# State-space loop of a decoder: the swapped product of B on GpSimd, B's two parts to TensorE unsummed, the sine in SBUF

## The chip, the cores and the metric

The kernel runs on one core of one Trainium2 chip. The metric is the device time of one execution, in microseconds (us). The core's engines are named as in the profile: PE is TensorE (PEld its weight loads), DVE is VectorE, ACT is ScalarE, POOL is GpSimd, SP is the engine whose queue issues the DMAs.

## What is computed

The program is a whole decoder of two layers for a batch of B = 16 sequences of T = 56 positions and 256 channels. The change touches one sublayer, the attention-like mixer of the second layer, a state-space model with 64 heads. Its inputs B and C (64 state channels each, after a root-mean-square norm) get a bias for each head and are then turned by an angle that grows with the cumulated time step of the head. In short:

```
angle[b,t,h,s] = cumsum_t(dt[b,t,h]) * freq[h,s]
Brot = (B  + bias_B[h])  * cos(angle) + (B' + bias_B'[h]) * sin(angle)
Crot = (C  + bias_C[h])  * cos(angle) + (C' + bias_C'[h]) * sin(angle)
G[b,h,u,t] = sum_s Brot[b,u,h,s] * Crot[b,t,h,s]
M[b,h,u,t] = G * decay[b,h,u..t]            (zero for t < u)
y[b,t,h,:] = sum_u M[b,h,u,t] * (dt*x)[b,u,h,:]
```

B' and C' are B and C with the two channels of each pair swapped; the sign of the swap is folded into the frequency. The sine takes its argument in turns, reduced to the nearest whole turn.

## The kernel before

Everything is float32. Heads are taken two at a time: step k of the loop handles heads 2k and 2k+1, so there are NP2 = 32 steps. In a step a tile is 128 partitions (2 heads x 64 channels) by BT = 896 columns (16 x 56). Each engine has its own program, in a fixed written order, and they meet by semaphores. There is no scheduler: the order in the code is the order on the engine. In step k:

- **SP** loads the cumulated time of the two heads, broadcast to all partitions, into one of three buffers of frac (ssm_load_time), and the decay row into ab (ssm_load). It runs some steps ahead.
- **ScalarE** runs, in this order: ssm_cosine(k+1) (|frac| into fold, then the cosine into PSUM banks 6 and 7), every second step ssm_copy_y(k-2) (four small copies of y out of PSUM), ssm_sine(k+1) (the sine into PSUM banks 0 and 1), ssm_turns(k+3) (the time times the frequency, and its rounding, three passes).
- **VectorE** runs ssm_products(k): four products of the form (B or C plus bias) times cosine or sine, lines 1611 and 1614 (cosine, of B and C) and 1616 and 1617 (sine, of B' and C'), into the four planes of rt. Then ssm_scan(k), two scans that build the decay matrix, and ssm_decay(k-1), the product of G in PSUM with it, into mt. Each of these instructions has one operand in PSUM and one in SBUF; for the scans that is a copy of the identity in PSUM bank 5.
- **GpSimd** runs ssm_rotate(k), two additions: line 530 adds the two products of B into rb, line 532 those of C into rc. Then ssm_fraction(k+2), line 524, the angle minus its rounding. Four times in the loop it also copies a chunk of inputs into uh (ssm_inputs, line 544, two copies).
- **TensorE** runs ssm_mix(k), line 891: for each of 16 sequences and each of two heads one small matmul, 64 rows by 64 columns of the array, into PSUM banks 2 and 3. Then ssm_y(k-1), line 903, eight matmuls of the decayed G of step k-1 with the inputs.

A float32 matmul appears in the trace as two records, so the 32 matmuls of ssm_mix are 64 records. rt and the cosine are held once; rb, rc, dec and mt twice. The loop ends with the copy of the last y, after which VectorE gates it.

Ahead of this sublayer GpSimd clears padding: memsets of dtc, rb, mt and uh (lines 514 to 517), then one small operation on fcol (line 520). VectorE waits for that (line 1562) before it goes on with the sublayer's layer norm.

## Time and profile before

| | us |
|---|---|
| median of 3 runs | 1315.14 (1311.89 to 1315.83) |
| the profiled execution, its own time | 1315.32 |
| its span from the first to the last instruction | 1313.5 |
| the loop, from VectorE's first product to the end of TensorE's last y | 330.8 to 573.4 |

Times within the span are counted from its start. The profiled execution's own time is 1.8 us more than its span, which is what lies around it. The loop is 242.6 us of the span. A duration in a row is that of an instruction from start to end; on VectorE and GpSimd the next instruction starts up to 0.08 us before the end of the last, so a step is best counted from start to start.

### The profile page before, as it was taken

How to read it: one execution, taken by the hardware profiler on the slowest of the kernel's cores; microseconds unless marked ns; L12 is line 12 of the kernel's file. 1: busy time of each engine (PE TensorE's matmuls, PEld its weight loads, DVE VectorE, ACT ScalarE, POOL GpSimd, SP SyncE). 2: the span in 40 equal slices, each digit the busy share in tenths (PEclk: the TensorE clock that was granted, in tenths of full speed). 3: DMA queues.
4: the chain of work that ended last, by engine and by line, in shares of the span. 5: the costliest groups of instructions: out<-in, count | busy, mean ns of one | idle time of the engine just before them, and what ended most of it. 6: DMA issues, size and time to landing. Idle time of an engine off the chain costs nothing.

```text
span 1313.5 us, 18948 instructions
## 1 busy us (share of the span) xinstructions
PE 1107.3 (84%) x7248; PEld 620.8 (47%) x7248; DVE 889.3 (68%) x1242; ACT 580.8 (44%) x825; POOL 687.3 (52%) x407
## 2 busy tenths in 40 slices
PE   7877789778377777757999979999999999999881
PEld 3466445333377767753444424444444444444341
DVE  3443654364899999964556675777777777776347
ACT  4322311155688888721233235444455444445310
POOL 2000000201789898811466527888888888887600
PEclk9865889889555555558999978999999999999995
DMA  8000000030344545302111101000000000000000
GB/s 261 0 3 2 0 0 1 0 79 5 99 139 116 141 116 140 88 1 75 50 49 56 54 4 31 16 17 16 16 16 32 16 16 16 16 4 4 9 4 29
...
## 3 DMA queue, kind: packets, MB, share of 16 engines
...
## 4 chain that ended last, share of the span: by engine, by line
PE 48%; issue 23%; DVE 21%; POOL 5%; ACT 2%; DMA 1%; SPq 0%; DVEq 0%; POOLq 0%; ACTq 0%
PE PS L1047 10%; PE PS L1013 6%; PE PS L1030 5%; PE PS L1036 5%; PE PS L952 4%; PE PS L961 4%; PE PS L1058 3%; DVE dec L1626 2%; DVE cn L1758 2%; PE PS L972 2%; PE PS L1064 2%; DVE mt L1635 2%; DVE rt L1614 2%; DVE rt L1617 2%; DVE rmp L1734 1%
## 5 line engine op out<-in xcount | busy, mean ns | idle before, releaser
L1734 DVE TENSOR_REDUCE rmp<-PS 128x1 f32<-128x500 f32 x336 | 211.2, 675 | 99.4 <-PE PS L1013 99.1
L1404 ACT ACTIVATE pe<-PS 125x896 f32<-125x896 f32 x192 | 172.2, 916 | 217.1 <-PE PS L1036 213.6
L592 POOL TENSOR_TENSOR psm<-psm,pe 125x896 f32<-125x896 f32 x96 | 199.9, 2082 | 38.3 <-ACT pe L1404 33.3
L1047 PE MATMUL PS<-pe,kvr 125*64 125x448 f32 x768 | 165.3, 552 | 0.0
L588 POOL TENSOR_TENSOR psm<-pe 125x896 f32<-125x896 f32 x48 | 105.1, 2189 | 55.4 <-ACT pe L1404 30.0
L514 POOL MEMSET dtc<- 64x1024 f32 x1 | 0.9, 944 | 233.2 <-DVE xT L1558 233.2
L891 PE MATMUL PS<-rc,rb 64*64 64x56 f32 x2048 | 63.1, 312 | 68.8 <-POOL rc L532 68.8
L1013 PE MATMUL PS<-khi,qa 128*128 128x500 f16 x336 | 111.4, 390 | 5.3 <-DVE rmp L1734 2.4
L903 PE MATMUL PS<-uh,mt 128*128 128x32 f32 x512 | 115.6, 402 | 0.0
L903 PEld LDWEIGHTS PS<-uh,mt 128*128 128x128 f32 x512 | 111.5, 330 | 3.2
L615 POOL TENSOR_TENSOR cn<-cn 96x448 f32<-96x448 f32 x64 | 70.3, 1127 | 76.5 <-PE PS L972 56.2
L1698 DVE TENSOR_TENSOR cn<-PS,rqt 96x448 f32<-96x448 f32 x128 | 69.4, 611 | 57.1 <-PE PS L961 57.1
L1030 PE MATMUL PS<-qa,khi 128*125 128x448 f16 x384 | 105.9, 357 | 0.0
L1036 PE MATMUL PS<-qb,klo 65*125 65x448 f16 x384 | 105.7, 356 | 0.0
L524 POOL TENSOR_TENSOR frac<-frac,sq 128x896 f32<-128x896 f32 x32 | 67.6, 2114 | 59.8 <-ACT sq L1287 59.8
L891 PEld LDWEIGHTS PS<-rc,rb 64*64 64x64 f32 x2048 | 58.5, 220 | 72.9 <-DVE mt L1635 45.8
L530 POOL TENSOR_TENSOR rb<-rt 128x896 f32<-128x896 f32 x32 | 66.8, 2088 | 40.4 <-DVE rt L1616 40.1
L1047 PEld LDWEIGHTS PS<-pe,kvr 125*64 125x64 f32 x768 | 46.6, 136 | 69.7 <-issue 67.6
L1013 PEld LDWEIGHTS PS<-khi,qa 128*128 128x128 f16 x336 | 27.9, 97 | 97.7 <-DVE rmp L1734 61.6
L532 POOL TENSOR_TENSOR rc<-rt 128x896 f32<-128x896 f32 x32 | 66.7, 2085 | 0.0
L1626 DVE TENSOR_TENSOR_SCAN dec<-ab,PS 128x448 f32<-128x448 f32 x64 | 65.8, 1070 | 0.0
L1030 PEld LDWEIGHTS PS<-qa,khi 128*125 128x125 f16 x384 | 52.1, 138 | 26.8 <-issue 3.6
...
## 6 DMA issues: line engine op xcount, KB each, us to landing
...
```

The costliest lines, as they stand in the source:

```text
L588: g.tensor_tensor(psm[:, k, :, :], tile[0], tile[1], ALU.add).then_inc(c_pa, 1)
L592: g.tensor_tensor(psm[:, k, :, :], psm[:, k, :, :], tile[nth], ALU.add).then_inc(c_pa, 1)
L615: ins = g.tensor_tensor(rot[:, hf, r, :], rp4[:, hf, 2 * r, :], rp4[:, hf, 2 * r + 1, :], ALU.add)
L891: mm = pe.matmul(PS[64 * b2:64 * b2 + 64, 2 + h2, i * T:(i + 1) * T], rb[rows, k % 2, b * T:b * T + TP], rc[rows, k % 2, b * T:(b + 1) * T ...
L903: mm = pe.matmul(PS[:, 4, at:at + 4 * HD], mt[:, k % 2, 2 * i:2 * i + 2, :].rearrange("p h t -> p (h t)"), uh[:, k // CHUNK % 2, i, k % CH ...
L1013: pe.matmul(PS[:, row_bank(b, n), 0:S // 3], qa[:, b, :, :].rearrange("p h t -> p (h t)")[:, k * P:(k + 1) * P], khi[:, b % 3, j * (S // 3 ...
L1030: pe.matmul(PS[0:KP, 2 * (j % 2) + hf, 0:NT], khi[:, b % 3, keys], queries[:, hf * NT:(hf + 1) * NT], start=True, stop=False)
L1036: mm = pe.matmul(PS[0:KP, 2 * (j % 2) + hf, 0:NT], klo[:, b % 3, keys], qb2[:, b % 2, hf * NT:(hf + 1) * NT], start=False, stop=True)
L1047: mm = pe.matmul(PS[DC * hf:DC * hf + DC, 4, 0:NT], kvr[:, b % 3, j, :], pe3[:, j % TILES, hf, :], start=j == 0, stop=j == KT - 1)
L1404: act.activation(pe3[:, j % TILES, :, :], PS[0:KP, 2 * (j % 2):2 * (j % 2) + 2, 0:NT], ACT.Exp).then_inc(c_ex, 1)
L1626: ins = v.tensor_tensor_scan(dec[:, k % 2, cut], ab[:, k % 2, cut], eye_t, 0.0, ALU.mult, ALU.add)
L1734: v.tensor_reduce(rmp[:, n // QB, n % QB:n % QB + 1], PS[:, (6 if b == 0 else 5) + n % 2, 0:S // 3], AX, ALU.max).then_inc(c_mr, 1)
```

## The change

It does six things in the loop, and one outside it.

- The sine is written by ScalarE over its own argument in SBUF (frac), where it went to PSUM banks 0 and 1. frac gets a fourth buffer, and its loads wait for the readers of the sine.
- VectorE no longer makes the product of B' with the sine. Three products are left. The one of C' with the sine now has both tensor operands, bcn and frac, in SBUF.
- GpSimd makes the product of B' with the sine, in place in the second part of a new tile rtb. The bias is added ahead of it: in odd steps by GpSimd itself (a tensor_scalar, with a wait for its own result), in even steps by ScalarE (ssm_shift_b).
- GpSimd no longer adds the two products of B.
- TensorE takes both parts of B as weights and sums in PSUM: 64 matmuls for a step where there were 32.
- Waits change with it: a new part of B waits for the mix of two steps ago, TensorE for m_cr (cosine products), m_tb and m_rc.
- Outside: the memset of rb (128x1808) becomes one of rtb (128x3616).

The core of the diff:

```diff
-        rt = sb("rt", [P, 4, BT], where=p4)
-        rb = sb("rb", [P, 2, BT + 8], where=p4)
+        rtb = sb("rtb", [P, 2, 2, BT + 8], where=p4)
+        rtc = sb("rtc", [P, 2, BT], where=p4)
...
-                if k >= 3:
-                    sp.wait_ge(m_sin, k - 2)
+                if k >= 4:
+                    sp.wait_ge(m_tc, k - 3)
+                    sp.wait_ge(m_tb, k - 3)
...
-            g.memset(rb[:], 0.0).then_inc(s_c4, 1)
+            g.memset(rtb[:], 0.0).then_inc(s_c4, 1)
...
             def ssm_rotate(k):
                 if k >= 2:
                     g.wait_ge(m_g, k - 1)
-                g.wait_ge(m_tb, k + 1)
-                g.tensor_tensor(rb[:, k % 2, 0:BT], rt[:, 0, :], rt[:, 1, :], ALU.add).then_inc(m_rb, 1)
+                g.wait_ge(m_sin, k + 1)
+                shifted = rtb[:, k % 2, 1, 0:BT]
+                if k % 2:
+                    own.step(g.tensor_scalar(shifted, bcn[:, 1, :], bias[:, 1, k:k + 1], None, ALU.add))
+                else:
+                    g.wait_ge(m_bb, k // 2 + 1)
+                g.wait_ge(m_sin, k + 1)
+                g.tensor_tensor(shifted, shifted, frac[:, k % 4, :], ALU.mult).then_inc(m_tb, 1)
                 g.wait_ge(m_tc, k + 1)
-                g.tensor_tensor(rc[:, k % 2, :], rt[:, 2, :], rt[:, 3, :], ALU.add).then_inc(m_rc, 1)
+                g.tensor_tensor(rc[:, k % 2, :], rtc[:, 0, :], rtc[:, 1, :], ALU.add).then_inc(m_rc, 1)
...
-                pe.wait_ge(m_rb, k + 1)
+                pe.wait_ge(m_cr, k + 1)
+                pe.wait_ge(m_tb, k + 1)
                 pe.wait_ge(m_rc, k + 1)
                 for b in range(B):
                     i, b2 = b // 2, b % 2
-                    for h2 in range(2):
-                        rows = slice(64 * h2, 64 * h2 + 64)
-                        mm = pe.matmul(PS[64 * b2:64 * b2 + 64, 2 + h2, i * T:(i + 1) * T], rb[rows, k % 2, b * T:b * T + TP],
-                                       rc[rows, k % 2, b * T:(b + 1) * T], start=True, stop=True)
+                    for part in range(2):
+                        for h2 in range(2):
+                            rows = slice(64 * h2, 64 * h2 + 64)
+                            mm = pe.matmul(PS[64 * b2:64 * b2 + 64, 2 + h2, i * T:(i + 1) * T],
+                                           rtb[rows, k % 2, part, b * T:b * T + TP],
+                                           rc[rows, k % 2, b * T:(b + 1) * T], start=part == 0, stop=part == 1)
...
             def ssm_sine(k):
 
-                if k >= 1:
-                    act.wait_ge(m_tc, k)
-                halves = frac[:, k % 3, :].rearrange("p (s n) -> p s n", s=2)
-                act.activation(sin_t, halves, ACT.Sin, scale=TWO_PI).then_inc(m_sin, 1)
+                act.wait_ge(m_cos, k + 1)
+                act.activation(frac[:, k % 4, :], frac[:, k % 4, :], ACT.Sin, scale=TWO_PI).then_inc(m_sin, 1)
+
+            def ssm_shift_b(k):
+
+                if k >= 2:
+                    act.wait_ge(m_g, k - 1)
+                act.activation(rtb[:, k % 2, 1, 0:BT], bcn[:, 1, :], ACT.Identity, bias=bias[:, 1, k:k + 1]).then_inc(m_bb, 1)
...
                 if k + 1 < NP2:
                     ssm_sine(k + 1)
+                if k % 2 and k + 1 < NP2:
+                    ssm_shift_b(k + 1)
                 if k + 3 < NP2:
                     ssm_turns(k + 3)
...
                 v.wait_ge(m_cos, k + 1)
-                if k >= 1:
-                    v.wait_ge(m_rb, k)
+                if k >= 2:
+                    v.wait_ge(m_g, k - 1)
                 v.scalar_tensor_tensor(halves[0], halves[4], bias[:, 0, k:k + 1], cos_t, ALU.add, ALU.mult)
                 if k >= 1:
                     v.wait_ge(m_rc, k)
                 v.scalar_tensor_tensor(halves[2], halves[6], bias[:, 2, k:k + 1], cos_t, ALU.add, ALU.mult).then_inc(m_cr, 1)
                 v.wait_ge(m_sin, k + 1)
-                v.scalar_tensor_tensor(halves[1], halves[5], bias[:, 1, k:k + 1], sin_t, ALU.add, ALU.mult).then_inc(m_tb, 1)
-                v.scalar_tensor_tensor(halves[3], halves[7], bias[:, 3, k:k + 1], sin_t, ALU.add, ALU.mult).then_inc(m_tc, 1)
+                v.scalar_tensor_tensor(rtc[:, 1, :], bcn[:, 3, :], bias[:, 3, k:k + 1], frac[:, k % 4, :], ALU.add, ALU.mult).then_inc(m_tc, 1)
```

The code is easier to follow by the order of instructions. On GpSimd, two steps in the middle of the loop (k = 3 and 4) stand so before; a row has its line, the operation, output<-inputs and the semaphores that it waits for:

```order
L530 TENSOR_TENSOR rb<-rt 128x896 [waits ssm_tb,ssm_g]
L532 TENSOR_TENSOR rc<-rt 128x896 [waits ssm_tc]
L524 TENSOR_TENSOR frac<-frac,sq 128x896 [waits ssm_turns]
L530 TENSOR_TENSOR rb<-rt 128x896 [waits ssm_tb,ssm_g]
L532 TENSOR_TENSOR rc<-rt 128x896 [waits ssm_tc]
L524 TENSOR_TENSOR frac<-frac,sq 128x896 [waits ssm_turns]
```

And so after (the lines are those of the changed kernel, a dozen or so higher):

```order
L534 TENSOR_SCALAR rtb<-bcn,bias 128x896 [waits ssm_sin,ssm_g]
L538 TENSOR_TENSOR rtb<-rtb,frac 128x896 [waits ssm_sin,gpsimd_own]
L540 TENSOR_TENSOR rc<-rtc 128x896 [waits ssm_tc]
L526 TENSOR_TENSOR frac<-frac,sq 128x896 [waits ssm_turns]
L538 TENSOR_TENSOR rtb<-rtb,frac 128x896 [waits ssm_shiftedB,ssm_sin,ssm_g]
L540 TENSOR_TENSOR rc<-rtc 128x896 [waits ssm_tc]
L526 TENSOR_TENSOR frac<-frac,sq 128x896 [waits ssm_turns]
```

The addition into rb has gone, and the product with frac, the sine, stands in its place; in the odd step a tensor_scalar stands ahead of it. The addition into rc still waits for VectorE (ssm_tc).

On VectorE, one step (k = 3) before, its products, its scans and the decay of step 2:

```order
L1611 SCALAR_TENSOR_TENSOR rt<-bcn,bias,PS 128x896 [waits ssm_rotB,ssm_cos]
L1614 SCALAR_TENSOR_TENSOR rt<-bcn,bias,PS 128x896 [waits ssm_rotC]
L1616 SCALAR_TENSOR_TENSOR rt<-bcn,bias,PS 128x896 [waits ssm_sin]
L1617 SCALAR_TENSOR_TENSOR rt<-bcn,bias,PS 128x896
L1626 SCALAR_TENSOR_TENSOR dec<-ab,PS 128x448 [waits ssm_mt,ssm_a_bcast_1]
L1626 SCALAR_TENSOR_TENSOR dec<-ab,PS 128x448
L1635 TENSOR_TENSOR mt<-PS,dec 128x2x8x56 [waits ssm_g,ssm_y,ssm_scan]
```

And after:

```order
L1630 SCALAR_TENSOR_TENSOR rtb<-bcn,bias,PS 128x896 [waits ssm_g,ssm_cos]
L1633 SCALAR_TENSOR_TENSOR rtc<-bcn,bias,PS 128x896 [waits ssm_rotC]
L1635 SCALAR_TENSOR_TENSOR rtc<-bcn,bias,frac 128x896 [waits ssm_sin]
L1644 SCALAR_TENSOR_TENSOR dec<-ab,PS 128x448 [waits ssm_mt,ssm_a_bcast_1]
L1644 SCALAR_TENSOR_TENSOR dec<-ab,PS 128x448
L1653 TENSOR_TENSOR mt<-PS,dec 128x2x8x56 [waits ssm_g,ssm_y,ssm_scan]
```

One product has gone. The third row's inputs are now bcn and frac, both in SBUF, where it read a sine in PSUM; and it is the only instruction of the step without PS among its inputs.

## Rows read from the trace of the kernel before

**Rows 1.** The page: clock granted to TensorE in 40 slices; the mix's group.
```profile
PEclk9865889889555555558999978999999999999995
...
L891 PE MATMUL PS<-rc,rb 64*64 64x56 f32 x2048 | 63.1, 312 | 68.8 <-POOL rc L532 68.8
```

**Rows 2.** Busy time of each engine over the whole loop.
```profile
core 0: us, PE busy (x) PEld busy (x) DVE busy (x) ACT busy (x) POOL busy (x), PEclk, DMA share, GB/s
330.80:573.40 242.60, 176.57 (x2560) 169.91 (x2560) 230.80 (x224) 185.30 (x242) 202.46 (x102) 0.50 0.41 114
```

**Rows 3.** VectorE in order of time, one step: start, duration (us), instruction.
```profile
491.06 1.07 DVE L1635 TENSOR_TENSOR mt<-PS,dec 128x896 f32<-128x896 f32 x1
492.04 1.14 DVE L1611 SCALAR_TENSOR_TENSOR rt<-bcn,bias,PS 128x896 f32<-128x896 f32 x1
493.10 1.14 DVE L1614 SCALAR_TENSOR_TENSOR rt<-bcn,bias,PS 128x896 f32<-128x896 f32 x1
494.15 1.14 DVE L1616 SCALAR_TENSOR_TENSOR rt<-bcn,bias,PS 128x896 f32<-128x896 f32 x1
...
496.27 2.06 DVE L1626 TENSOR_TENSOR_SCAN dec<-ab,PS 128x448 f32<-128x448 f32 x2
498.25 1.07 DVE L1635 TENSOR_TENSOR mt<-PS,dec 128x896 f32<-128x896 f32 x1
```

**Rows 4.** GpSimd in order of time, the same step.
```profile
492.33 2.12 POOL L524 TENSOR_TENSOR frac<-frac,sq 128x896 f32<-128x896 f32 x1
495.44 2.10 POOL L530 TENSOR_TENSOR rb<-rt 128x896 f32<-128x896 f32 x1 [0.99 <-DVE rt L1616]
497.49 2.09 POOL L532 TENSOR_TENSOR rc<-rt 128x896 f32<-128x896 f32 x1
```

**Rows 5.** ScalarE in order of time, a copy of y and a pass over frac.
```profile
490.90 1.07 ACT L1314 COPY ua<-PS 64x128 f32<-64x128 f32 x4 [1.13 <-PE PS L903]
...
495.80 0.93 ACT L1294 ACTIVATE fold<-frac 128x896 f32<-128x896 f32 x1
```

**Rows 6.** TensorE in order of time, the same step.
```profile
492.52 1.97 PE L891 MATMUL PS<-rc,rb 64*64 64x56 f32 x64 [1.65 <-POOL rc L532]
494.42 3.62 PE L903 MATMUL PS<-uh,mt 128*128 128x32 f32 x16
```

**Rows 7.** Who waited for whom in the loop: us in total, times, longest.
```profile
POOL rb L530 <- DVE rt L1616: 40.1, 28, 13.3
...
DVE rt L1614 <- POOL rc L532: 2.8, 5, 0.8
```

**Rows 8.** A later stage: VectorE and GpSimd together in order of time.
```profile
925.55 2.08 POOL L592 TENSOR_TENSOR psm<-psm,pe 125x896 f32<-125x896 f32 x1
...
925.91 2.21 DVE L1758 TENSOR_TENSOR cn<-cx,rden 128x448 f32<-128x448 f32 x1
...
927.60 2.46 POOL L588 TENSOR_TENSOR psm<-pe 125x896 f32<-125x896 f32 x1
```

**Rows 9.** Groups on VectorE by shape, and all instructions of line 1758.
```profile
L1758 DVE TENSOR_TENSOR cn<-cx,rden x16: 624/2194/2291, 840.1 to 1245.0; 128x448 f32<-128x448 f32 x16
...
L1552 DVE TENSOR_TENSOR acc<-acc,wgu 128x448 f32<-128x448 f32 x14 | 8.7, 624 | 0.5
```

**Rows 10.** Groups on GpSimd by shape: a copy and a one-column operation.
```profile
L544 POOL COPY uh<-ua 64x1024 f32<-64x1024 f32 x8 | 8.3, 1034 | 0.5
...
L515 POOL MEMSET rb<- 128x1808 f32 x1 | 1.6, 1602 | 0.0
...
L520 POOL TENSOR_SCALAR fcol<-fcol,sgn 128x32 f32<-128x32 f32 x1 | 0.4, 362 | 0.1
```

**Rows 11.** Before the loop, in order of time: VectorE's first instruction of the stage.
```profile
257.09 0.14 DVE L1563 TENSOR_SCALAR alog<-alog 64x1 f32<-64x1 f32 x1 [8.34 <-POOL fcol L520]
```

**Rows 12.** GpSimd's first and last additions of the loop, in order of time.
```profile
334.22 2.08 POOL L530 TENSOR_TENSOR rb<-rt 128x896 f32<-128x896 f32 x1 [13.33 <-DVE rt L1616]
...
562.16 2.08 POOL L532 TENSOR_TENSOR rc<-rt 128x896 f32<-128x896 f32 x1
```

More of the change, by code:

```diff
@@ L189, in decoder @@
         uh = sb("uh", [P, 2, PAIRS, CHUNK, 2, 2 * HD], where=p4)
-        frac = sb("frac", [P, 3, BT], where=p4)
+        frac = sb("frac", [P, 4, BT], where=p4)
         fold = sb("fold", [P, BT], where=p4)
-        rt = sb("rt", [P, 4, BT], where=p4)
-        rb = sb("rb", [P, 2, BT + 8], where=p4)
+        rtb = sb("rtb", [P, 2, 2, BT + 8], where=p4)
+        rtc = sb("rtc", [P, 2, BT], where=p4)
         rc = sb("rc", [P, 2, BT], where=p4)
@@ L198, in decoder @@
         yss = sb("yss", [P, PAIRS], where=p4)
-        bsq, bst = ([rt[:, k, n * NT:(n + 1) * NT] for n in range(2)] for k in (2, 3))
+        bsq, bst = ([rtb[:, k, n, 0:NT] for n in range(2)] for k in range(2))
         zx_banks = ((6, 7),) * 4 + ((2, 3), (4, 5)) * 2
-        dts = rt[0:NH, 0:2, :].rearrange("p s (k n) -> p (s k) n", k=2)
-        cos_t, sin_t = (PS[:, k:k + 2, 0:NT] for k in (6, 0))
+        dts = rtc[0:NH].rearrange("p s (k n) -> p (s k) n", k=2)
+        cos_t = PS[:, 6:8, 0:NT]
         eye_t = PS[:, 5, 0:NT]
         turn = sq[:].rearrange("p s c n -> p s (c n)")
-        gT = rt
+        gT = rtb[:].rearrange("p s k n -> p (s k) n")
         ysq = frac
@@ L304, in decoder @@
         d_ts = sem("ssm_time_stored")
-        m_cr, m_tb, m_tc, m_rb, m_rc, m_sc = (sem("ssm_" + n) for n in ("cos_read", "tb", "tc", "rotB", "rotC", "scan"))
+        m_bb, m_cr, m_tb, m_tc, m_rc, m_sc = (sem("ssm_" + n) for n in ("shiftedB", "cos_read", "tb", "tc", "rotC", "scan"))
         m_abc = [sem(f"ssm_a_bcast_{n}") for n in range(2)]
-        m_tbc = [sem(f"ssm_time_bcast_{n}") for n in range(3)]
+        m_tbc = [sem(f"ssm_time_bcast_{n}") for n in range(4)]
         m_g, m_mt, m_y, m_yc = (sem("ssm_" + n) for n in ("g", "mt", "y", "y_copied"))
@@ L371, in ssm_load_time @@
             def ssm_load_time(k):
-                if k >= 3:
-                    sp.wait_ge(m_sin, k - 2)
+                if k >= 4:
+                    sp.wait_ge(m_tc, k - 3)
+                    sp.wait_ge(m_tb, k - 3)
                 for h2 in range(2):
-                    sp.dma_start(frac[64 * h2:64 * h2 + 64, k % 3, :],
-                                 t_scr[2 * k + h2:2 * k + h2 + 1].broadcast_to((64, BT))).then_inc(m_tbc[k % 3], 16)
+                    sp.dma_start(frac[64 * h2:64 * h2 + 64, k % 4, :],
+                                 t_scr[2 * k + h2:2 * k + h2 + 1].broadcast_to((64, BT))).then_inc(m_tbc[k % 4], 16)
             sp.wait_ge(d_ts, 16)
-            for k in range(3):
+            for k in range(4):
                 ssm_load_time(k)
@@ L384, in _ @@
             ssm_load(1)
-            for k in range(3, NP2):
+            ssm_load(2)
+            for k in range(4, NP2):
                 ssm_load_time(k)
@@ L523, in ssm_fraction @@
                 g.wait_ge(m_tu, k + 1)
-                g.tensor_tensor(frac[:, k % 3, :], frac[:, k % 3, :], turn[:, k % 2, :], ALU.subtract).then_inc(m_fr, 1)
+                g.tensor_tensor(frac[:, k % 4, :], frac[:, k % 4, :], turn[:, k % 2, :], ALU.subtract).then_inc(m_fr, 1)
             def ssm_rotate(k):
@@ L1279, in ssm_turns @@
             def ssm_turns(k):
-                act.wait_ge(m_tbc[k % 3], 32 * (k // 3 + 1))
-                own.done(act.activation(frac[:, k % 3, :], frac[:, k % 3, :], ACT.Copy, scale=fcol[:, k:k + 1]))
+                act.wait_ge(m_tbc[k % 4], 32 * (k // 4 + 1))
+                own.done(act.activation(frac[:, k % 4, :], frac[:, k % 4, :], ACT.Copy, scale=fcol[:, k:k + 1]))
                 if k >= 2:
@@ L1285, in ssm_turns @@
                 own.wait()
-                own.step(act.activation(turn[:, k % 2, :], frac[:, k % 3, :], ACT.Copy, bias=ROUND))
+                own.step(act.activation(turn[:, k % 2, :], frac[:, k % 4, :], ACT.Copy, bias=ROUND))
                 act.activation(turn[:, k % 2, :], turn[:, k % 2, :], ACT.Copy, bias=-ROUND).then_inc(m_tu, 1)
@@ L1293, in ssm_cosine @@
                     act.wait_ge(m_cos, k)
-                own.step(act.activation(fold[:], frac[:, k % 3, :], ACT.Abs))
+                own.step(act.activation(fold[:], frac[:, k % 4, :], ACT.Abs))
                 if k >= 1:
@@ L1330, in _ @@
             ssm_sine(0)
+            ssm_shift_b(0)
             for k in range(NP2):
@@ L1605, in ssm_products @@
             def ssm_products(k):
-                halves = [t.rearrange("p (s n) -> p s n", s=2) for t in [rt[:, n, :] for n in range(4)] + [bcn[:, n, :] for n in range(4)]]
+                halves = [t.rearrange("p (s n) -> p s n", s=2) for t in [rtb[:, k % 2, 0, 0:BT], rtb[:, k % 2, 1, 0:BT], rtc[:, 0, :], rtc[:, 1, :]]
+                          + [bcn[:, n, :] for n in range(4)]]
                 v.wait_ge(m_cos, k + 1)
-                if k >= 1:
-                    v.wait_ge(m_rb, k)
+                if k >= 2:
+                    v.wait_ge(m_g, k - 1)
                 v.scalar_tensor_tensor(halves[0], halves[4], bias[:, 0, k:k + 1], cos_t, ALU.add, ALU.mult)
```

## The prediction, on record before the changed kernel ran

> **What bounds the kernel now.** I read first how busy the engines are in the stage that the change touches, the loop, 242.6 us from 330.8 to 573.4 us. VectorE is busy 230.8 us (95%), GpSimd 202.5, ScalarE 185.3 and TensorE 176.6 (73%), the last at a granted clock of 0.50, its lower level of 1.2 GHz [rows 2]. Then I read a step in order of time. VectorE's decay starts at 491.06 and again at 498.25, so a step is 7.19 us, and no row between has idle time. Start to start a product costs 1.06 us (493.10 to 494.15), four of them 4.23, the two scans 1.98, the decay 0.98: together 7.19 [rows 3]. GpSimd's three additions of 2.04 to 2.06 us fill 6.2, and it sits idle for 0.99 us until VectorE's product at line 1616 is there [rows 4]. TensorE's mix takes 1.97 us and y 3.62, then it waits 1.65 us for GpSimd [rows 6]. The waits of the whole loop agree: GpSimd waited 40.1 us for VectorE, VectorE 2.8 us for GpSimd [rows 7]. So VectorE bounds the step, GpSimd follows at a distance of 1 us, and work that goes over from one to the other is only a gain up to that 1 us.
>
> **The change, part by part.**
>
> VectorE loses one product: 1.06 us a step, which would make its own work 6.13 us. That is the whole offer, 32 x 1.06 = 34 us at most.
>
> GpSimd exchanges an addition for a multiplication of the same shape. No row has the multiplication with this shape; I take the additions' 2.05 us [rows 4], since the number of operands and columns is the same. In 16 odd steps it gets a tensor_scalar over 896 columns. Bounds: a plain copy of 1024 columns took 1.03 us [rows 10], so 0.9 us for 896 below; the two-input 2.08 us above [rows 4]. It reads one tile and a column, and the operation with a column at line 520 had 0.36 us for 32 columns [rows 10], so it has some more fixed cost than the copy, not a second stream. I take 1.15 us, and 0.05 for the wait for its own result: 16 x 1.2 = 19.2 us. Nothing on GpSimd hides that once its 1 us of idle time is gone. The Trainium skill (GPSIMD Engine Reference, section 4.1) puts one-input work roughly at line rate on this engine; by that the tensor_scalar would be some 0.9 us and the sum 4 us lower.
>
> The product that is left with the sine (C') now reads two tensors from SBUF. This is the point on which the forecast turns. In the loop before, VectorE has no such instruction beside GpSimd's [rows 3]. In a later stage it has one: line 1758, 448 columns, both inputs in SBUF. It starts at 925.91 while a GpSimd addition runs (925.55, 2.08 us), and takes 2.21 us: it ends at 928.12, 0.49 us after the end of that addition. The next GpSimd addition, 927.60, takes 2.46 us, 0.38 more than the 2.08 of its like [rows 8]. The same shape with two SBUF inputs takes 0.62 us where GpSimd is at rest (line 1552), and line 1758 has a median of 2.19 over 16, its shortest 0.62 [rows 9]. So such an instruction waits for the GpSimd instruction in flight to end, runs, and holds back the next one for its streaming time. The Trainium skill (SBUF — State Buffer, Who interferes with whom) says it so: a VectorE instruction with two SBUF inputs and a GpSimd one that reads SBUF exclude each other for a whole instruction, and the first to issue wins. The trace agrees, and its row also shows the waiting VectorE instruction let in between two GpSimd ones; by the rule alone either could be next, and the wait could be a second instruction long.
>
> What that costs here. The C' product comes 1.06 us after the cosine product of C, which waits for line 532 of the step before (rc). At that time GpSimd is 1.1 us into line 524 (ssm_fraction), so the product waits about 0.9 us for it, and then holds GpSimd back. For 448 columns that was 0.38 us; VectorE needs 1.07 us for 896 columns [rows 3] and 0.62 for 448 [rows 9], so 448 more cost 0.45, and the hold is 0.38 + 0.45, some 0.85 us. VectorE's own step becomes 6.13 + 0.9 = 7.0 us, below what GpSimd now has: 6.15 + 0.85 = 7.0 in even steps, 8.2 in odd ones. GpSimd is the new bound. The circle closes on it: the addition into rc, the fraction, the held start, the shift, the product, the next addition into rc.
>
> TensorE: 64 more records. The mix is 64 records in 1.97 us [rows 6], each 0.31 long [rows 1], so (1.97 - 0.31) / 63 = 26 ns apart; 128 make 1.97 + 64 x 0.026 = 3.65 us. Bounds: nothing (if the clock doubles), and 4.6 us (if a second pair on the same tile waits for the first, 0.04 us each). With y its round is 3.65 + 3.62 = 7.3, hidden under GpSimd's mean of 7.9 below. At the end of the loop it isn't hidden: the last mix costs 1.7 us more.
>
> ScalarE: 16 passes ssm_shift_b, each like line 1294's 0.93 us [rows 5]. It is hidden, but narrowly. In an odd step ScalarE copies y(k-2), which TensorE ends 7.3 us after the addition into rc (before: 5.6); then come the copy 1.07, the sine 0.9, the shift 0.95, so the product of the next even step can start 10.6 us after that addition; GpSimd comes to it after 11.1. What is late next, if the mix is over 0.5 us longer, is this chain. The sine no longer waits for m_tc, and needs nothing in exchange but its own cosine's end, under 0.1 us. The loads of frac: each waits for m_tb instead of m_sin, and lies behind the decay's load on SP; with the fourth buffer it lands a step ahead of ssm_turns, which itself is two steps ahead. I cost them at nothing; if one were late by 1 us, line 524 has over 2 us of margin.
>
> Outside: rb's memset took 1.60 us for 1808 columns [rows 10]; 3616 take 1.5 more. VectorE sat idle 8.34 us until line 520 behind it was done [rows 11], so all 1.5 us are on the path.
>
> The sum, on GpSimd's path. From its first addition, 334.22, to the end of the last, 564.24, are 230.0 us [rows 12]. Of it 64 additions and 30 fractions at 2.04 to 2.05 and four pairs of copies (2.1 a pair) are 200.6; the rest is idle. After: 200.6 + 19.2 (shifts) + 31 x 0.85 = 26.4 (holds) = 246.2, so 16.2 more. The first product needs the sine and its shift, not VectorE's product, and starts some 1.5 us earlier: -1.5. The last mix +1.7, the memset +1.5. Together +17.9 us on the profiled execution's own 1315.3 (its span of 1313.5 and 1.8 around it), which is 0.2 us from the median of the runs: **1333 us**.
>
> **The rivals.** *No hold:* the C' product runs beside GpSimd without cost (for: it is another operation than line 1758's; against: the same two operands from SBUF). GpSimd then needs 219.8 us, and TensorE's round of 7.3 bounds: from the third mix on 30 rounds, 0.11 longer than before each (+3.3), ahead of them one shift on GpSimd (+1.2), and the memset 1.5: 1321 us. *Faster:* no hold, and TensorE's fuller rounds bring its clock to 1.0, as it has in the stages after the loop [rows 1]. Then GpSimd's 219.8 bounds, 10.2 less than before: -10.2 - 1.5 - 3 (a third of the last mix and two y, 9.2 us [rows 6], at the higher clock) + 1.5 = -13.2, or 1302 us. It decides from the hold: with over 0.3 us a step there is no gain at any clock (14.7 + 3.2 - 26.4 + 31 x 0.27 = 0). Before, TensorE was at 0.50 throughout at 73% busy [rows 2]; it will be at over 90%. The Trainium skill (TensorE: Matmul & The Clock Gate, What's actually happening) has activity release the throttle, which speaks for this half of the rival. With the hold a faster clock gives only 2 to 4 us. *A dear shift:* the tensor_scalar costs as a two-input instruction, 0.93 more in 16 steps: 1348 us. *A slow mix:* the pair on one tile serialises beyond the bound above, 5.2 us for a mix; TensorE's round is 8.9 and bounds, 32 us more: 1365 us.
>
> **How the numbers follow.** Forecast 0.62 (its own range 1326 to 1342, with the shift from 0.9 to 1.4 us and the hold from 0.6 to 1.1), no hold 0.11, faster 0.06, dear shift 0.11, slow mix 0.05, something else 0.05. The range 1320 to 1350 holds the forecast, the dear shift and most of no hold. Within 0.3% of the median is 1311.2 to 1319.1 us, which is about what can be told from no change. Faster 0.07; the same 0.05, from the lower edge of no hold; slower 0.88.
>
> **What would show it.** The C' product with durations of about 2 us instead of 1.14, each ending about 1 us after a GpSimd instruction, and the next GpSimd one (line 534 or 538 of the changed kernel) near 2.9 us or, the shift, near 2.0; GpSimd over 95% busy in the loop; VectorE with waits for rc; a mix near 3.65 us; the steps in turn near 7 and 8.2 us. It is wrong if the product keeps 1.1 us, if the shift takes 2 us, or if TensorE waits for nobody.

## The result: 1358.9 us, 3.3% slower, and above the range

| | before | after |
|---|---|---|
| median of the runs | 1315.5 us (1311.9 to 1319.7) | 1358.9 us (1357.4 to 1359.2) |
| ratio, 95% interval | | 1.0326 [1.0294, 1.0358] |
| span of the profiled execution | 1313.5 us | 1355.2 us |
| start of VectorE's first product to start of the last copy of y | 330.9 to 573.4 us | 336.1 to 615.9 us |

The prediction was 1333 us with a range of 1320 to 1350 us. The direction was right, the size was not: +43 us where it had +18.

The page, for [rows 1]: the granted clock in 40 slices, and the mix's group.

```profile
PEclk9855999889676666657899997999999999999995
...
L901 PE MATMUL PS<-rc,rtb 64*64 64x56 f32 x4096 | 119.7, 306 | 81.5 <-POOL rc L540 72.9 <-issue 8.6
```

The busy time over the loop, for [rows 2]:

```profile
core 0: us, PE busy (x) PEld busy (x) DVE busy (x) ACT busy (x) POOL busy (x), PEclk, DMA share, GB/s
336.10:615.90 279.80, 200.75 (x4608) 193.82 (x4608) 220.86 (x192) 202.27 (x258) 265.38 (x118) 0.63 0.35 98
```

The loop takes 37.2 us more, and GpSimd is now the full engine: 265.4 of 279.8 us (95%), with VectorE at 79%. An odd step of GpSimd in order of time, for [rows 4] (line 540 is the addition into rc, 526 the fraction, 534 the shift, 538 the product of B'), then the start of the even one:

```profile
499.50 2.10 POOL L540 TENSOR_TENSOR rc<-rtc 128x896 f32<-128x896 f32 x1
501.54 2.12 POOL L526 TENSOR_TENSOR frac<-frac,sq 128x896 f32<-128x896 f32 x1
503.61 3.38 POOL L534 TENSOR_SCALAR rtb<-bcn,bias 128x896 f32<-128x896 f32 x1
507.08 2.09 POOL L538 TENSOR_TENSOR rtb<-rtb,frac 128x896 f32<-128x896 f32 x1
509.12 2.08 POOL L540 TENSOR_TENSOR rc<-rtc 128x896 f32<-128x896 f32 x1
...
511.15 2.11 POOL L526 TENSOR_TENSOR frac<-frac,sq 128x896 f32<-128x896 f32 x1
513.67 2.48 POOL L538 TENSOR_TENSOR rtb<-rtb,frac 128x896 f32<-128x896 f32 x1 [0.42 <-ACT rtb L1320]
516.10 2.10 POOL L540 TENSOR_TENSOR rc<-rtc 128x896 f32<-128x896 f32 x1
```

From one addition into rc to the next are 9.62 us in the odd step (499.50 to 509.12) and 6.98 in the even one (to 516.10). The prediction had 8.2 and 7.0: the odd step is where it went wrong, and the row that differs is the shift, 3.38 us for a predicted 2.0 with its hold. (The 0.42 us for which this even step's product waited for ScalarE's shift is the only such wait in the loop past its first step, and its hold is shorter by about as much; in the other even steps nothing waits, and the product, or the copy that stands ahead of it, takes the whole hold, 2.9 us for the product.) VectorE beside it, for [rows 3]:

```profile
501.63 1.15 DVE L1633 SCALAR_TENSOR_TENSOR rtc<-bcn,bias,PS 128x896 f32<-128x896 f32 x1 [0.99 <-POOL rc L540]
...
502.69 1.91 DVE L1635 SCALAR_TENSOR_TENSOR rtc<-bcn,bias,frac 128x896 f32<-128x896 f32 x1
...
504.52 2.05 DVE L1644 TENSOR_TENSOR_SCAN dec<-ab,PS 128x448 f32<-128x448 f32 x2
...
511.23 1.15 DVE L1633 SCALAR_TENSOR_TENSOR rtc<-bcn,bias,PS 128x896 f32<-128x896 f32 x1 [2.06 <-POOL rc L540]
```

The C' product (line 1635) issues at 502.69, while the fraction runs to 503.66, and ends at 504.60, 0.94 us after it; the shift that starts at 503.61 is held. That is the exclusion of the two engines as forecast from [rows 8]. All instructions of the two lines (least, median, most ns):

```profile
L534 POOL TENSOR_SCALAR rtb<-bcn,bias x16: 2515/3366/3381, 348.4 to 600.4; 128x896 f32<-128x896 f32 x16
```
```profile
L1635 DVE SCALAR_TENSOR_TENSOR rtc<-bcn,bias,frac x32: 1147/1906/2831, 338.3 to 601.5; 128x896 f32<-128x896 f32 x32
```

So a tensor_scalar that nobody holds takes 2.52 us and a held one 3.37: the hold is 0.85 us, exactly the forecast's, and the instruction itself costs over twice the forecast's 1.15. Three of the 16 shifts are not held. The last is one of them; with it and the two instructions behind it GpSimd's work ends, for [rows 12]:

```profile
338.07 2.07 POOL L538 TENSOR_TENSOR rtb<-rtb,frac 128x896 f32<-128x896 f32 x1 [11.77 <-ACT rtb L1320]
...
600.43 2.52 POOL L534 TENSOR_SCALAR rtb<-bcn,bias 128x896 f32<-128x896 f32 x1
603.03 2.08 POOL L538 TENSOR_TENSOR rtb<-rtb,frac 128x896 f32<-128x896 f32 x1
605.07 2.08 POOL L540 TENSOR_TENSOR rc<-rtc 128x896 f32<-128x896 f32 x1
```

The waits of the loop, for [rows 7]: us in total, times, longest.

```profile
PE PS L901 <- POOL rc L540: 72.9, 26, 10.2
ACT ua L1329 <- PE PS L914: 44.5, 14, 9.6
DVE rtc L1633 <- POOL rc L540: 41.6, 18, 4.8
```

VectorE waited 41.6 us for GpSimd, where before GpSimd had waited 40.1 for VectorE. Ahead of the loop, for [rows 10, 11], the memset of rtb took 3.11 us and VectorE sat idle until line 522 behind it:

```profile
258.15 0.15 DVE L1581 TENSOR_SCALAR alog<-alog 64x1 f32<-64x1 f32 x1 [9.87 <-POOL fcol L522]
```

### The profile page after: what moved, and what is told of

Its sections match the earlier page's. It is cut to its first block, busy times and chain, and to the rows that moved or that the text cites. A ratio compares the mean times of both kernels' runs of the same rounds, so it can differ in the third digit from the quotient of the medians.

```text
span 1355.2 us, 23135 instructions
## 1 busy us (share of the span) xinstructions
PE 1134.6 (84%) x9296; PEld 645.4 (48%) x9296; DVE 879.1 (65%) x1210; ACT 598.0 (44%) x841; POOL 752.2 (56%) x423
## 4 chain that ended last, share of the span: by engine, by line
PE 48%; issue 21%; POOL 16%; DVE 10%; ACT 2%; DMA 0%; SPq 0%; POOLq 0%; DVEq 0%; ACTq 0%
PE PS L1058 10%; PE PS L1024 6%; PE PS L1041 5%; POOL rtb L538 5%; PE PS L1047 5%; PE PS L963 4%; PE PS L972 4%; POOL rc L540 3%; POOL rtb L534 3%; POOL frac L526 3%; PE PS L1069 3%; DVE cn L1776 2%; PE PS L983 2%; PE PS L1075 2%; PE PS L856 2%
## 5 line engine op out<-in xcount | busy, mean ns | idle before, releaser
L901 PE MATMUL PS<-rc,rtb 64*64 64x56 f32 x4096 | 119.7, 306 | 81.5 <-POOL rc L540 72.9
L901 PEld LDWEIGHTS PS<-rc,rtb 64*64 64x64 f32 x4096 | 114.0, 212 | 86.4 <-issue 86.0
L538 POOL TENSOR_TENSOR rtb<-rtb,frac 128x896 f32<-128x896 f32 x32 | 76.3, 2384 | 13.8 <-ACT rtb L1320 12.2
L914 PE MATMUL PS<-uh,mt 128*128 128x32 f32 x512 | 83.7, 326 | 0.3 <-issue 0.3
L914 PEld LDWEIGHTS PS<-uh,mt 128*128 128x128 f32 x512 | 79.8, 245 | 3.1 <-issue 0.4
L540 POOL TENSOR_TENSOR rc<-rtc 128x896 f32<-128x896 f32 x32 | 66.7, 2084 | 1.0 <-DVE rtc L1635 1.0
```

Of the source, the lines that this page charges most:

```text
L538: g.tensor_tensor(shifted, shifted, frac[:, k % 4, :], ALU.mult).then_inc(m_tb, 1)
L540: g.tensor_tensor(rc[:, k % 2, :], rtc[:, 0, :], rtc[:, 1, :], ALU.add).then_inc(m_rc, 1)
L901: mm = pe.matmul(PS[64 * b2:64 * b2 + 64, 2 + h2, i * T:(i + 1) * T], rtb[rows, k % 2, part, b * T:b * T + TP], rc[rows, k % 2, b * T:(b + ...
L914: mm = pe.matmul(PS[:, 4, at:at + 4 * HD], mt[:, k % 2, 2 * i:2 * i + 2, :].rearrange("p h t -> p (h t)"), uh[:, k // CHUNK % 2, i, k % CH ...
```

## The experiments

The theory after this result: GpSimd bounds the loop; of what came on it some 40 us are the 16 tensor_scalars at 2.52 us and some 24 the holds, against the 29.4 us that it had stood idle before between its first and last addition (230.0 - 200.6), most of which is now used. The rivals were that the new instruction is only dear because of the hold, that TensorE's two parts (a mix of 3.72 us) or ScalarE's chain through the copy of y set the step, and that the start of the loop was lost to the memset. Each run was measured beside the kernel before on its chip, where that kernel's median was 1315.0 to 1316.7 us; the rows shown are of one execution of each.

| run | edit | median us | ratio to before [95%] |
|---|---|---|---|
| e1 | all shifts on ScalarE | 1337.5 | 1.0165 [1.0132, 1.0198] |
| e2 | C' read from PSUM | 1338.7 | 1.0171 [1.0147, 1.0194] |
| e3 | e1 and e2 | 1329.4 | 1.0094 [1.0075, 1.0114] |
| e4 | second part left out of the sum | 1356.9 | 1.0311 [1.0293, 1.0328] |
| e5 | memset of rtb's pads alone | 1353.9 | 1.0286 [1.0266, 1.0306] |
| e6 | shift as a tensor_tensor | 1348.9 | 1.0247 [1.0222, 1.0273] |
| e7 | before, memset of pads alone | 1315.6 | 1.0000 [0.9990, 1.0011] |
| e9 | before, sine in SBUF | 1347.0 | 1.0249 [1.0226, 1.0271] |
| e10 | after, B' product on VectorE | 1316.4 | 1.0012 [0.9999, 1.0026] |
| e11 | e3, pads, copy of y later | 1315.6 | 0.9998 [0.9981, 1.0014] |
| e12 | the two schemes in turn | 1317.0 | 1.0000 [0.9981, 1.0018] |

**e8: the disputed price by itself.** In the kernel before, ahead of the loop, GpSimd also does each operation over 896 and 448 columns; only the durations in its trace are read.

```
+ g.tensor_copy(o, a)
+ g.tensor_scalar(o, a, pcol, None, ALU.add)
+ g.tensor_scalar(o, a, pcol, None, ALU.mult)
+ g.tensor_scalar(o, a, 1.5, None, ALU.add)
+ g.tensor_tensor(o, a, b, ALU.add)      # and ALU.mult
+ g.tensor_tensor(o, a, pcol.broadcast_to((P, n)), ALU.add)
```

> The kernel before with 28 extra instructions on GpSimd, one after the other, in a stretch where VectorE waits for GpSimd: a copy, a tensor_scalar with a column (add, multiply), a tensor_scalar with a constant, a tensor_tensor (add, multiply) and an add of a broadcast column, each twice on 128x896 and twice on 128x448. The times of the rows count, not the kernel's, which gets some 50 us more. Theory: copy 0.9, tensor_scalar with a column 2.5 (and about 1.3 for 448), with a constant the same or less, tensor_tensor 2.08 for both operations. Rival (the tensor_scalar is slow only in the loop, through VectorE beside it): about 1.1 us here.

GpSimd in order of time, in the order of the edit:

```profile
271.12 0.93 POOL L525 COPY dec<-uh 128x896 f32<-128x896 f32 x1
272.15 2.52 POOL L526 TENSOR_SCALAR dec<-uh,bias 128x896 f32<-128x896 f32 x1
274.77 2.53 POOL L527 TENSOR_SCALAR dec<-uh,bias 128x896 f32<-128x896 f32 x1
277.38 2.45 POOL L528 TENSOR_SCALAR dec<-uh 128x896 f32<-128x896 f32 x1
279.92 2.07 POOL L529 TENSOR_TENSOR dec<-uh 128x896 f32<-128x896 f32 x1
282.06 2.07 POOL L530 TENSOR_TENSOR dec<-uh 128x896 f32<-128x896 f32 x1
284.21 1.68 POOL L531 TENSOR_TENSOR dec<-uh,bias 128x896 f32<-128x896 f32 x1
...
294.42 0.56 POOL L525 COPY dec<-uh 128x448 f32<-128x448 f32 x1
295.07 1.40 POOL L526 TENSOR_SCALAR dec<-uh,bias 128x448 f32<-128x448 f32 x1
```

VectorE and ScalarE had nothing to do in this stretch, and a tensor_scalar takes 2.52 us with a column, adding or multiplying, and 2.45 with a constant: it is the instruction, not its surroundings. From 448 to 896 columns it gains 1.12 us, 2.5 ns a column against 0.8 for the copy ((0.93 - 0.56) / 448), so it streams slower; it isn't a fixed cost. Carried on to 32 columns this line gives 1.40 - 416 x 0.0025 = 0.36 us, which is just what line 520 has [rows 10]: that row showed what an instruction costs at the start, and could not show the price of a column. The same shift written as a tensor_tensor with the column broadcast costs 1.68, and two full inputs 2.07.

**e6: that cheaper form in the kernel.**

```
- g.tensor_scalar(shifted, bcn[:, 1, :], bias[:, 1, k:k + 1], None, ALU.add)
+ g.tensor_tensor(shifted, bcn[:, 1, :], bias[:, 1, k:k + 1].broadcast_to((P, BT)), ALU.add)
```

> In odd steps GpSimd adds the bias by a tensor_tensor with the bias column broadcast over 896 columns, in place of the tensor_scalar. Theory (the tensor_scalar's 2.5 us is the price of that operation, and a two-input instruction is cheaper): the shift costs 2.08 us instead of 2.52, 0.44 x 16 = 7 us less, 1352 us; with the hold the row reads 2.9 instead of 3.37. Rival (the 2.5 us come from reading the bias column, whatever the operation): 2.5 us or more again, no change.

Measured 1348.9, 10.0 us less than after and 3 below what was expected, since the new form costs 1.68 us where 2.08 was expected. Its shifts:

```profile
L534 POOL TENSOR_TENSOR rtb<-bcn,bias x16: 1679/2527/2556, 346.6 to 591.0; 128x896 f32<-128x896 f32 x16
```

1.68 us unheld and 2.53 held: the hold is 0.85 again. 16 x 0.84 = 13.4 us of cheaper shifts brought 10; GpSimd's wait for ScalarE's shifts grew from 12.2 to 18.9 us.

**e1: the shifts of all steps on ScalarE.** GpSimd keeps three instructions a step and the hold.

```
- if k % 2: own.step(g.tensor_scalar(shifted, ...)) else: g.wait_ge(m_bb, k // 2 + 1)
+ g.wait_ge(m_bb, k + 1)
- if k % 2 and k + 1 < NP2: ssm_shift_b(k + 1)
+ if k + 1 < NP2: ssm_shift_b(k + 1)
```

> The bias of B' is added by ScalarE in every step; GpSimd's tensor_scalar is gone, the port hold stays. Theory (GpSimd bounds, and its tensor_scalar costs 2.5 us besides the hold of 0.85): GpSimd loses 16 x 2.5 = 40 us of work; its step would be 7.0 us in all, but ScalarE, with one pass more in every second step and a wait for y in its queue, comes close behind it at 7.6 to 7.8 us a step. So some 22 to 30 us less than the changed kernel: 1329 to 1337 us. Rival (the doubled mix on TensorE is the cost): within 5 us of the changed kernel, 1354 to 1359. Rival (the chain through ScalarE is the cost): slower than the changed kernel, since ScalarE has more to do.

Measured 1337.5, 21.4 less, 0.5 above the upper end of what was expected. 16 x 2.6 = 42 us left GpSimd, and half came back. Its wait for ScalarE's shift is now 31.9 us, where after had 12.2 (11.8 or 11.9 of either lie before GpSimd's first product), and its wait for VectorE 19.5 for 1.0, against shorter holds:

```profile
POOL rtb L535 <- ACT rtb L1317: 31.9, 20, 11.9
```

**e2: C' copied once into two free PSUM banks**, so that its product reads one tensor from SBUF; the shift stays a tensor_scalar in odd steps.

```
+ cswap = PS[:, 0:2, 0:NT]     # v.tensor_copy(cswap, C') once, ahead of the loop
- v.scalar_tensor_tensor(rtc[:, 1, :], bcn[:, 3, :], bias[:, 3, k:k + 1], frac[:, k % 4, :], ...)
+ v.scalar_tensor_tensor(halves[3], cswap, bias[:, 3, k:k + 1], frac[:, k % 4, :] in halves, ...)
```

> C' is copied once into the two PSUM banks that the sine left free, and VectorE's product reads it there, so this product has one SBUF tensor instead of two; all else as in the changed kernel. Theory (such a product and a GpSimd instruction exclude each other): the product goes from 1.9 back to 1.14 us, the GpSimd instruction after it from 3.37 to 2.5 (tensor_scalar) and from 2.7 to 2.1 (product), 0.85 less in each of 31 steps: 23 to 27 us less, 1332 to 1336 us. Rival (the product is slow only because its sine comes late, the hold is something else): no change beyond 5 us.

Measured 1338.7, 20.2 less, where 23 to 27 were expected. The groups of the three instructions concerned (busy us, mean ns):

```profile
L539 POOL TENSOR_TENSOR rtb<-rtb,frac 128x896 f32<-128x896 f32 x32 | 66.8, 2089 | 18.6 <-ACT rtb L1321 17.1
...
L535 POOL TENSOR_SCALAR rtb<-bcn,bias 128x896 f32<-128x896 f32 x16 | 40.5, 2533 | 0.1
L1637 DVE SCALAR_TENSOR_TENSOR rtc<-PS,bias,frac 128x896 f32<-128x896 f32 x32 | 36.7, 1146 | 5.0 <-ACT frac L1315 5.0
```

The product has 1.15 us for a mean of 1.80, GpSimd's product 2.09 for 2.38, the tensor_scalar 2.53 for 3.21. One operand moved out of SBUF took the hold away on both sides; what stays is the tensor_scalar's own 2.53 us. Of the 23.8 us of holds (added up below) 20.2 came back as time: GpSimd's wait for ScalarE's shift went from 12.2 to 17.1 us.

**e3: both.** 

> Both edits: all shifts on ScalarE and C' in PSUM. Theory: GpSimd 6.15 us a step, VectorE 6.13, ScalarE about 6.7 to 7.1, TensorE 7.3 at the lower clock: a step of 7.3 us set by TensorE and ScalarE, some 37 to 42 us less than the changed kernel, 1317 to 1322 us, that is about level with the kernel before. If the two savings just added: 1310 us. Rival (TensorE's mix was the cost all along): over 1345 us.

Measured 1329.4, 29.5 less than after and 7 above the upper end of what was expected. The two savings of 21 and 20 don't add, they bring 29.5. GpSimd has 6.2 us of work a step left, as before, yet its additions into rc are 7.67 us apart ((576.74 - 339.09) / 31; before 7.29). It waits for ScalarE's shift, ScalarE for y, TensorE for its own stream. ScalarE, then TensorE, in one place:

```profile
486.78 1.01 ACT L1307 ACTIVATE PS<-fold,cst 128x896 f32<-128x896 f32 x1
491.10 1.08 ACT L1327 COPY ua<-PS 64x128 f32<-64x128 f32 x4 [3.31 <-PE PS L912]
```
```profile
480.77 2.81 PE L899 MATMUL PS<-rc,rtb 64*64 64x56 f32 x91
486.19 1.32 PE L899 MATMUL PS<-rc,rtb 64*64 64x56 f32 x37 [2.60 <-issue]
487.44 3.62 PE L912 MATMUL PS<-uh,mt 128*128 128x32 f32 x16
```

**e11: e3 with that chain cut.** ScalarE copies y behind the next step's sine and shift, and GpSimd clears only rtb's pads.

```
- if k >= 3 and k % 2 == 1: ssm_copy_y(k - 2)     # ahead of ssm_sine(k + 1), ssm_shift_b(k + 1)
+ if k >= 3 and k % 2 == 1: ssm_copy_y(k - 2)     # behind them
- g.memset(rtb[:], 0.0)
+ g.memset(rtb[:, :, :, BT:BT + 8], 0.0)
```

> All shifts on ScalarE and C' in PSUM, as in the run with both repairs (1329.4 us); in addition only the pad columns of rtb are cleared on GpSimd, and ScalarE copies y after the sine and the shift of the next step and no longer ahead of them. Theory that the run with both repairs was held by ScalarE's copy of y, which waits for TensorE ahead of the sine and the shift that GpSimd needs: GpSimd's wait for the shift (45.2 us there) falls below 20 us, and with the pads' 5 us the time is 1308 to 1320 us. Rival, that TensorE's stops inside a mix (13.6 us there) or its two parts hold the step whatever ScalarE does: the waits move from the shift to the mix, only the pads' 5 us come back, and the time is 1322 to 1327 us.

Measured 1315.6, 13.8 less than e3, the kernel before's own time. The run has two edits; if the pads are worth e5's 5.0 us here too, the copy's place is worth some 9 (an estimate). The time is the first theory's, its number for the wait is not: GpSimd's whole wait for the shift fell from 45.2 to 36.0 us and not below 20, and over the loop past its first step (340 us on) from 33.5 us, longest 5.0, to

```profile
POOL rtb L536 <- ACT rtb L1318: 23.0, 21, 1.9
```

and ScalarE is now as full as VectorE was before (332 to 562 us):

```profile
332.00:562.00 230.00, 191.16 (x4427) 184.86 (x4430) 194.40 (x187) 213.88 (x267) 200.82 (x102) 0.61 0.44 119
```

213.9 of 230 us, 93%, and it waited for other engines for 6.2 us of them. From one pass of line 1303 to the next, where ScalarE waits for nobody, are 7.98 us with a copy of y between (520.36 to 528.34) and 6.76 without (to 535.10): 7.37 on the mean, more than the 7.19 that VectorE had needed. GpSimd's additions into rc are 7.34 us apart ((561.34 - 333.74) / 31), so ScalarE sets the step: the bound has gone on to the third engine. That is read from one trace, that of an execution 4.3 us above this run's median; no run shortens ScalarE's work and leaves the rest as it is. The end of the loop is dearer too: from GpSimd's end to the start of the last copy of y are 13.2 us, for 9.1 before, as TensorE is still at the y ahead and the last mix takes 3.72 us for 1.97.

**e12: even steps as after, odd ones as before.** Even: sine in SBUF, shift by ScalarE, B' on GpSimd. Odd: sine in PSUM, both products on VectorE. The pads and the place of the copy of y are as in e11. In short (the sine and the loads of frac follow the parity too):

```
+ if k % 2 == 0:
+     g.wait_ge(m_bb, k // 2 + 1)
+     g.wait_ge(m_sin, k + 1)
+     g.tensor_tensor(shifted, shifted, frac[:, k % 4, :], ALU.mult).then_inc(m_tb, 1)
...
+ if k % 2:
+     v.scalar_tensor_tensor(halves[1], halves[5], bias[:, 1, k:k + 1], sin_t, ...).then_inc(m_tb, 1)
+     v.scalar_tensor_tensor(halves[3], halves[7], bias[:, 3, k:k + 1], sin_t, ...).then_inc(m_tc, 1)
+ else:
+     v.scalar_tensor_tensor(rtc[:, 1, :], bcn[:, 3, :], bias[:, 3, k:k + 1], frac[:, k % 4, :], ...).then_inc(m_tc, 1)
```

> Even steps as in the kernel after (sine in SBUF, the shift by ScalarE, the B product on GpSimd), odd steps as in the kernel before (sine in PSUM, both sine products on VectorE), B's two parts unsummed in all; pads alone cleared, the copy of y after sine and shift. No tensor_scalar is left on GpSimd. Theory that the loss was the tensor_scalar and the port hold, and nothing that TensorE or ScalarE do: GpSimd has 6.15 us of work in an even step and 4.1 in an odd one, VectorE 6.15 and 0.8 of hold in an even one and 7.19 in an odd one, mean 7.05 against 7.19 in the kernel before, so 16 times 0.25 = 4 us less than the kernel before: 1305 to 1315 us. Rival, that TensorE's two parts and its stops inside a mix, or ScalarE's extra shift, hold the even steps: 1316 us or more, with the mix or the copy of y as the last wait in those steps.

Measured 1317.0, ratio 1.0000: missed by 2 us, and no gain. The number is the rival's, 1316 or more. The waits of the loop (340 to 570 us):

```profile
POOL rc L540 <- DVE rtc L1643: 46.5, 15, 5.2
PEld PS L901 <- DVE mt L1663: 33.3, 14, 4.3
PE PS L901 <- DVE mt L1663: 31.8, 14, 4.2
ACT ua L1335 <- PE PS L914: 19.3, 8, 8.4
...
PE PS L901 <- issue: 6.9, 7, 1.8
```

The longest waits are for VectorE, so TensorE's parts don't hold it in most steps and the rival's mechanism is not what the waits show, but ScalarE still waits for y. Its additions into rc are 7.39 us apart on the mean, where the kernel before has 7.29 by the same measure and 0.14 less was expected. Which of the hold (the even steps' C' product takes 2.03 us on the mean, 0.89 over 1.14), ScalarE's waits and the stops of TensorE took those 0.24 us a step, this run doesn't tell. From GpSimd's end to the start of the last copy of y are 11.5 us here, for 9.1 before.

**e4: the second part left out of the sum** (B times cosine alone is multiplied: the product with the sine is computed and not used).

```
- for part in range(2): ... start=part == 0, stop=part == 1
+ for part in range(1): ... start=True, stop=True
```

> TensorE takes only the cosine part of B (32 matmuls a step as before); the second part, which GpSimd still computes, is left out of the sum. Theory: TensorE's mix is hidden behind GpSimd, and only the last one counts: 0 to 4 us less than the changed kernel, 1355 to 1359 us. Rival (the doubled mix, by itself or through the copy of y and the shift behind it on ScalarE, is the cost): 15 us less or more, 1344 us or under.

Measured 1356.9, 2.0 less: TensorE's 32 more matmuls a step (64 records) are hidden under GpSimd. Not even the 2 us need be theirs: the first product starts 1.8 us earlier here, at 334.30, ahead of any mix.

**e10: the two parts alone.** After, but VectorE makes all four products from a sine in PSUM, and GpSimd only C's sum and the fraction.

> The other part alone: VectorE makes four products with the sine in PSUM as before, GpSimd's addition for B is dropped, and TensorE takes both parts, 64 matmuls a step. Nothing goes to GpSimd or ScalarE; the large memset stays. Theory: VectorE bounds at 7.19 us a step, GpSimd has 4.1 us; TensorE's round of 3.65 + 3.62 us at the lower clock is just over it, its clock rises at times, and its stream stops now and then for 1 to 2 us for instructions: 0 to 0.3 us a step, plus 3 to 5 us ahead of the loop: 1317 to 1330 us. Rival (the doubled mix costs as much as the rest of the change): 1340 us and over.

Measured 1316.4 (ratio 1.0012), just under the range expected. GpSimd is freed of a third of its work and nothing comes of it, since VectorE bounds as before (227 of 230 us busy); and the second part costs nothing measurable here either. The rows are of its fastest execution, 1313.0 us, in which the first product starts at 331.86, 1.0 us later than before:

```profile
332.00:562.00 230.00, 186.07 (x4446) 179.26 (x4447) 227.42 (x222) 183.08 (x237) 135.44 (x70) 0.67 0.47 119
```

**e9: the sine in SBUF alone**, in the kernel before: both sine products then read two tensors from SBUF (and frac has its fourth buffer, as in after); nothing moves to GpSimd.

```
- act.activation(sin_t, halves, ACT.Sin, scale=TWO_PI)      # PSUM
+ act.activation(frac[:, k % 4, :], frac[:, k % 4, :], ACT.Sin, scale=TWO_PI)
```

> The kernel before with only one part of the change: the sine goes to SBUF, over frac (four buffers), and both sine products of VectorE read it there, two SBUF tensors each. GpSimd and TensorE have their old work. Theory (such a product waits for the GpSimd instruction in flight and holds the next): VectorE, which bounds at 7.19 us a step, waits about 1 us or more ahead of the first of the two and GpSimd is held by both, so 1.0 to 3 us a step: 1345 to 1410 us, with products of 1.9 us and over in the rows. Rival (no exclusion; the cost was in the work that moved): within 4 us of the kernel before.

Measured 1347.0, 32 us more than before from this edit by itself. VectorE's first sine product has a mean of 1.86 us, the second 1.24, and GpSimd's held addition 2.75:

```profile
L531 POOL TENSOR_TENSOR rb<-rt 128x896 f32<-128x896 f32 x32 | 88.1, 2754 | 44.9 <-DVE rt L1615 44.5
...
L1615 DVE SCALAR_TENSOR_TENSOR rt<-bcn,bias,frac 128x896 f32<-128x896 f32 x32 | 59.6, 1863 | 0.0
L1616 DVE SCALAR_TENSOR_TENSOR rt<-bcn,bias,frac 128x896 f32<-128x896 f32 x32 | 39.6, 1238 | 0.0
```

**e5 and e7: the memset of the pads alone**, in the kernel after and in the one before.

```
- g.memset(rtb[:], 0.0)                      - g.memset(rb[:], 0.0)
+ g.memset(rtb[:, :, :, BT:BT + 8], 0.0)     + g.memset(rb[:, :, BT:BT + 8], 0.0)
```

> The changed kernel with the memset of rtb cut to the padding columns that TensorE can read (8 of each plane). Theory: VectorE's wait for GpSimd ahead of the loop, 9.87 us, falls by some 2.9 us, and with it the pause in which TensorE's clock goes down, so the loop starts 3 to 6 us earlier: 1353 to 1356 us. Rival (the later start of the loop has nothing to do with the memset): within 1.5 us of the changed kernel's 1358.9.

> The kernel before with the memset of rb cut to its padding columns. Theory: VectorE's wait of 8.34 us falls by 1.5 us, all of it on the path: 1.5 to 3 us less, 1312.5 to 1314 us. Rival (another wait ends there next): no change.

e5 measured 1353.9, 5.0 less: VectorE's wait is 6.86 us for 9.87, and the first product starts at 330.55 for 336.14. e7 measured 1315.6, no change: the wait is 6.84 us for 8.34, but the first product starts at 331.02 for 330.88. That expectation was missed. e5's, 3 to 6 us, was met.

## Why the prediction was wrong, step by step

- **GpSimd's shift: the step that failed.** "I take 1.15 us" from the plain copy of 1024 columns [rows 10], with two-input 2.08 us as the upper bound [rows 4]. Measured 2.52 us, in the kernel (16 of them, least 2515 ns), alone in e8, and with the hold gone in e2. Both rows were of other operations, and the true price lay outside both; that a one-input operation can't cost more than a two-input one was an assumption, and was wrong. 16 x (2.6 - 1.2) = 22 us of the 25.5 us missing, where 2.6 is the 2.52 and the gap to the next instruction. The prediction named this sign itself: it is wrong "if the shift takes 2 us". The Trainium skill (GPSIMD Engine Reference, section 4.1) puts one-input work at roughly line rate; the copy's 0.93 us agrees, this instruction's 2.52 does not, and the measurement decides. The "dear shift" rival had the direction, but took 2.08 and so stopped at 1348.
- **The hold: right in its mechanism and its 0.85 us; in sum 2.6 us too much.** Forecast 31 x 0.85 = 26.4 us. Measured on GpSimd: the product 32 x (2.384 - 2.08) = 9.7, the shift 16 x (3.211 - 2.52) = 11.1, the copies 11.3 - 8.3 = 3.0, together 23.8. e2 removes it by one operand and e9 makes it by one. The Trainium skill (SBUF — State Buffer, Who interferes with whom) says the first to issue wins; in most steps GpSimd is that one. In e1 GpSimd's product starts at 487.57 and the C' product 0.01 us later takes 3.01, nearly both lengths; at 495.59 the C' product is first and takes its own 1.14, and GpSimd's product, from 495.95, 2.73 for 2.08. The trace agrees. But the prediction had the exclusion last for a whole instruction, and for the tensor_scalar it does not. Twice in after the C' product came while one ran; the first, in order of time:

```profile
520.22 2.55 POOL L534 TENSOR_SCALAR rtb<-bcn,bias 128x896 f32<-128x896 f32 x1
520.45 1.75 DVE L1635 SCALAR_TENSOR_TENSOR rtc<-bcn,bias,frac 128x896 f32<-128x896 f32 x1
```

  It ends at 522.20, 0.57 us before the tensor_scalar, so with 1.15 us of its own it was let in about 0.83 us after that one's start (an estimate from these rows), and held nobody. The other, at 601.54, 1.11 us after a shift's start, took 1.15: it did not wait at all. A tensor_tensor in flight keeps it out to within 0.2 us of its end (504.60 - 1.15 = 503.45, for 503.66).

- **GpSimd's time, first instruction to last:** 338.07 to 607.15 = 269.1 us for a forecast 246.2 and 230.0 before: 200.6 + 16 x 2.52 = 40.3 + 28.2 of holds and gaps. So of the 22.9 us too little, 21.1 are the shift (40.3 for 19.2).
- **The start: mis-sized.** Forecast +1.5 for the memset; it took 1.51 more and VectorE waited 1.53 more, but the first product came 5.3 us later. Most of the rest is TensorE's granted clock in the stage between: 0.50 to 0.71 for 1.00 before in three groups of matmuls, which took 3.22 us for 1.69 (wdt), 4.62 for 3.27 (wbc) and 5.13 for 3.67 (wzx, at 312.59). The 5.3 is of one execution: with the same memset the first product came 3.4 to 4.2 us late in those of e1, e2, e3, e4 and e6, and 1.0 in that of e10. e5 gives 5.0 of it back. In e7, with 1.5 us less of idle time than before, wdt took 3.22 too and ate the gain. What sets the clock there stays open.
- **First product to first instruction on GpSimd: right.** Forecast -1.5; it came 1.93 us after the first product for 3.34 before, -1.4.
- **The tail: forecast +1.7, measured -0.4.** From GpSimd's end to the start of the last copy of y were 9.1 us before and 8.7 after. The last two y took 4.13 us for 7.03, at a granted clock of 0.69 on the mean in this stretch for 0.50, which paid for the longer mix.
- **TensorE and ScalarE:** a mix of 64 matmuls, 128 records, takes 3.72 us for the forecast's 3.65. It is hidden (e4, e10). The shift on ScalarE took 1.03 us, not 0.93, and the narrow cover that the prediction named was gone in one even step, whose product waited 0.42 us for it.
- **The clock:** 0.63 on the mean in the loop, not 0.50. The rival *faster* had the clock rise but needed the hold gone; with the hold GpSimd bounds, and the tail above is the only place where a gain from the clock is to be seen.

The prediction's four terms as measured: 5.3 (start) - 1.4 + 39.1 (GpSimd) - 0.4 (tail) = 42.6 us, for a forecast of 1.5 - 1.5 + 16.2 + 1.7 = 17.9. The span grew by 41.7; what lies behind the loop was 0.9 us shorter. The offer itself was 1.06 us a step of VectorE; in e11, with the tensor_scalar, the hold and the large memset gone, nothing came of it, as ScalarE then has 7.4 us a step.
